# Feed-forward blocks with second buffers, sums over two rows on VectorE, and LoRA products on 32-row groups of the array

## The chip, the cores and the metric

The kernel runs on one core of a Trainium2 chip. The metric is the time of one execution on the device in microseconds; three runs of a kernel are given by their median.

## The reference

Inputs are `x` (16 x 100 x 256) and a context (16 x 1444 x 256), all fp32. The layer is cross-attention and then a feed-forward part with LoRA experts, each behind a layer norm and with a residual.

- Attention: 1600 queries, all batches together, against 23104 keys, 16 heads of 16. Queries, keys, values and the softmax are rounded to 8-bit steps.
- Feed-forward, per token, with 8 experts (`E`), top 2 of a softmax router, rank 16 (`R`), hidden width 1024 (`FF`):

```
base = x @ W1 + b1
l1[e] = (x @ A1[e].T) @ B1[e].T * 2
a[e]  = gelu(base + l1[e])
ca[e] = a[e] * combine[e]
out   = (sum_e ca[e]) @ W2 + sum_e combine[e] * b2 + sum_e ((ca[e] @ A2[e].T) @ B2[e].T * 2)
```

All eight experts are computed for all tokens; `combine` is zero for six of them.

## The kernel before

The program has three stages. The first projects and quantizes keys, values and queries. The second, the attention loop, runs over 16 heads x 4 blocks of 400 queries x 3 bodies of 60 key tiles; scores, exponentials, row sums and value products go round TensorE, ScalarE and GpSimd, while VectorE takes maxima for the next block. The third, in `act_after`, `dve_after`, `pe_after` and `pool_after`, is the attention output projection, layer norm, router and feed-forward part. Each engine runs its own instructions in the order written and waits for semaphores of the others; there is no planner. SyncE issues nearly all transfers in one queue, in order: before the second stage it loads the weights of the third (`load_ffn`, lines 897 to 916), then the keys and values of the next bodies.

Between the stages GpSimd, in order, clears tiles, makes `sel_e` (one row of ones for each expert) and `mask_d` (line 1084: 32 selections that give a column for each expert with +1 on its 16 rows and -1 on those of the expert before), then fills `K3`, `y` and `xh`, for which TensorE and ScalarE wait.

The third stage works in columns of tokens: 128 hidden features on the partitions, one block of 400 tokens (`QB`) on the columns. Hidden rows `f` are 8 (`FC`), and an item is one pair (f, e): 64 items a block. Two rows `f` go together, the two items of one expert behind each other. For an item

- TensorE adds the LoRA product to what lies in a PSUM bank (line 693). The bank holds `base` and the product of the expert before; `t1d[:, e]`, all 128 LoRA rows under the mask of `e`, adds expert `e` and takes away `e - 1`. It therefore waits for the GELU of the item before in the same bank.
- ScalarE takes the GELU into `act_a`, a ring of four (line 476).
- VectorE multiplies it by `combB[:, e]`, the combine weights spread over the partitions, into `act_c`, a ring of 16 (line 583).
- GpSimd adds it to `mix[:, f]` (lines 438, 442).
- After eight items TensorE multiplies them by A2 into `T2`, in four 32-column groups of the array (`t2_batch`, line 663).

The four blocks are a hardware loop. Each one begins with the first LoRA product `t1` (line 671), eight masked copies of it (572), eight spread products with `sel_e` (677) and their copies (471), and ends with the output rows: for each of four batches 8 products of `mix` with W2, 2 for LoRA, 1 for b2 (lines 704 to 707), a sum with `x1`, and a store. The first LoRA product of the next block waits for `block_done`.

Layer norm (lines 504 to 522) and the router work on all 16 batches at a time. The scaling of the attention output (line 489) stands behind the wait for `x`.

## Time and profile before

| | |
|---|---|
| median of 3 runs | 8455.56 us (8446.69 to 8458.61) |
| profiled execution | 8446.47 us, span 8444.7 us |
| TensorE busy | 7981.2 us (95%) |
| VectorE busy | 6720.7 us (80%) |
| ScalarE busy | 5409.1 us (64%) |
| GpSimd busy | 5195.9 us (62%) |
| mean granted TensorE clock | 0.974 of 2.4 GHz |

PE is TensorE's products, PEld its weight loads, DVE VectorE, ACT ScalarE, POOL GpSimd, SP SyncE. The granted clock has two levels, 0.50 (1.2 GHz) and 1.00 (2.4 GHz); a stretch with both shows a mean. An fp32 product appears as two records. Products are pipelined, so where they follow each other the distance of their starts is what counts.

### The profile page before, as it was taken

What the parts mean: (1) busy time and instruction counts of PE and PEld (TensorE: products, weight loads), DVE (VectorE), ACT (ScalarE), POOL (GpSimd) and SP (SyncE); (2) the same over time, 40 slices, a digit from 0 to 9 for tenths busy, and PEclk for the clock granted to TensorE, in tenths of its full rate; (3) what the DMA queues carried; (4) which work ended last, traced back from release to release, by engine and by line L of the source; (5) the groups of instructions that cost most, each with busy time, mean ns of one, the idle gap of its engine ahead of it and who ended that gap; (6) DMA issues with size and microseconds to landing.
All of it is one profiled execution on the core that took longest, in us unless ns stands there. A gap on an engine that the chain in (4) does not pass through costs nothing.

```text
span 8444.7 us, 192076 instructions
## 1 busy us (share of the span) xinstructions
PE 7981.2 (95%) x60567; PEld 2495.3 (30%) x60567; DVE 6720.7 (80%) x6600; ACT 5409.1 (64%) x12187; POOL 5195.9 (62%) x3573
## 2 busy tenths in 40 slices
PE   7956999999999999999999999999999999999688
PEld 4511222222222222222222222222222222222343
DVE  8986888888888888888888888888888878888666
ACT  2314777777777777777777777777777777777233
POOL 5756666666666666666666666666666666666356
PEclk9968999999999999999999999999999999999789
DMA  5664020202020201111110202020202020200000
GB/s 161 209 209 92 24 38 23 39 19 44 17 45 15 46 17 40 23 37 25 32 30 25 38 25 37 23 39 20 42 19 44 14 47 16 42 19 25 10 4 4
DMA packets 324035, 354.05 MB, mean 42 GB/s; under 512 B 66273, under 2 KB 306349, under 8 KB 315373
## 3 DMA queue, kind: packets, MB, share of 16 engines
q1 hardware_dynamic: 323106, 343.01, 17.4%
q8 instruction: 462, 7.57, 0.4%
q14 instruction: 425, 3.47, 0.2%
q10 hardware_dynamic: 42, 0.00, 0.0%
HBM read 264.31 MB, written 78.41 MB: 41 GB/s over the span
## 4 chain that ended last, share of the span: by engine, by line
PE 87%; issue 4%; DVE 2%; POOL 2%; ACT 2%; DMA 1%; SPq 1%; ACTq 0%; DVEq 0%; POOLq 0%
PE psum L1522 30%; PE psum L1492 26%; PE psum L1433 17%; PE psum L1502 6%; PE psum L1403 3%; ACT y L1197 2%; POOL mix L442 1%; DVE act_c L583 1%; PE psum L704 1%; DMA v_int<-vo 1%; PE psum L1484 1%; PE psum L1567 1%; PE psum L1415 1%; PE psum L677 1%; PE psum L1391 0%
## 5 line engine op out<-in xcount | busy, mean ns | idle before, releaser
L1306 DVE TENSOR_REDUCE mpart<-psum 128x1 f32<-128x978 f32 (+1 forms) x5095 | 5775.9, 1172 | 1322.1 <-PE psum L1433 1258.3
L1197 ACT ACTIVATE y<-psum 128x400 f32<-128x400 f32 x11520 | 4995.2, 506 | 1892.7 <-PE psum L1522 1814.5
L1113 POOL TENSOR_SCALAR xh<-y 128x1600 f16<-128x1600 f32 x2880 | 4398.0, 1527 | 2613.5 <-PE psum L1502 1754.8
L1522 PE MATMUL psum<-QT,K 99*128 99x400 bf16 x11520 | 2991.8, 339 | 111.4 <-ACT yx L1181 69.1
L1492 PE MATMUL psum<-y,ones 128*17 128x400 f32 x23048 | 2528.5, 506 | 0.0
L1433 PE MATMUL psum<-K,QS 48*128 48x489 bf16 x8464 | 1481.9, 380 | 88.6 <-DVE mpart L1306 34.4
L1522 PEld LDWEIGHTS psum<-QT,K 99*128 99x128 bf16 x11520 | 798.7, 97 | 2413.4 <-ACT y L1197 1700.2
L1502 PE MATMUL psum<-xh,vwin 128*16 128x400 f16 x11528 | 1017.1, 334 | 0.5 <-POOL xh L1113 0.5
L1433 PEld LDWEIGHTS psum<-K,QS 48*128 48x128 bf16 x8464 | 372.0, 93 | 1091.7 <-issue 867.3
L1492 PEld LDWEIGHTS psum<-y,ones 128*17 128x17 f32 x23048 | 401.5, 95 | 760.8 <-issue 760.5
L1502 PEld LDWEIGHTS psum<-xh,vwin 128*16 128x16 f16 x11528 | 321.6, 90 | 620.9 <-issue 364.8
L583 DVE TENSOR_TENSOR act_c<-act_a,combB 128x400 f32<-128x400 f32 x256 | 314.4, 1301 | 55.7 <-ACT act_a L476 55.7
L1403 PE MATMUL psum<-wkv,srcT 128*128 128x512 f32 x736 | 323.9, 593 | 0.0
L442 POOL TENSOR_TENSOR mix<-mix,act_c 128x400 f32<-128x400 f32 x224 | 294.4, 1350 | 2.9 <-DVE act_c L583 2.9
L476 ACT ACTIVATE act_a<-psum,b1c 128x400 f32<-128x400 f32 x256 | 152.2, 594 | 166.2 <-PE psum L693 102.0
L693 PE MATMUL psum<-t1d,b1T 128*128 128x400 f32 x512 | 216.2, 531 | 18.7 <-ACT act_a L476 17.0
L438 POOL TENSOR_SCALAR mix<-act_c 128x400 f32<-128x400 f32 x32 | 24.1, 764 | 271.5 <-DVE act_c L583 271.5
L1403 PEld LDWEIGHTS psum<-wkv,srcT 128*128 128x128 f32 x736 | 136.5, 191 | 154.2 <-issue 154.2
L1032 POOL TENSOR_TENSOR kq<-kv,kinv 128x256 f32<-128x256 f32 x200 | 118.1, 622 | 89.6 <-DVE kinv L1253 89.6
L1433 PE MATMUL psum<-K,QL 48*128 48x489 bf16 x910 | 163.4, 379 | 3.3 <-DVE mpart L1306 2.8
L1144 ACT ACTIVATE part<-rest 128x1024 bf16<-128x1024 f32 x50 | 52.9, 1058 | 168.0 <-DVE rest L1264 168.0
L1064 POOL TENSOR_TENSOR vo<-vin,vinv 128x5120 f16<-128x5120 f32 x9 | 98.6, 10963 | 84.4 <-DMA v_int<-vo 49.2
(188 smaller groups left out, 2421.7 us busy)
## 6 DMA issues: line engine op xcount, KB each, us to landing
K<-kT_parts SPq DMA_DIRECT2D x288, 240.0 KB, 8.2
vwin<-v_int SPq DMA_DIRECT2D x579, 80.0 KB, 1.9
K1X<-kT_parts SPq DMA_DIRECT2D x772, 45.8 KB
kT_parts<-part SPq DMA_DIRECT2D x135, 256.0 KB, 2.9
src<-in_ctx_dram SPq DMA_DIRECT2D x46, 512.0 KB, 4.3
v_float<-kv SPq DMA_DIRECT2D x45, 512.0 KB, 4.9
vin<-v_float SPq DMA_DIRECT2D x9, 2560.0 KB, 15.4
K<-kT_parts SPq DMA_DIRECT2D x32, 450.9 KB
```

What stands on the lines that cost most here:

```text
L442: pool.tensor_tensor(mix[:, f, :], mix[:, f, :], act_c[:, i % CR, :], ALU.add).then_inc(mixed, 1)
L476: act.activation(act_a[:, i % AR, :], psum[:, bank, 0:QB], ACT.Gelu_apprx_tanh, bias=b1c[:, f:f + 1])\
L583: dve.tensor_tensor(act_c[:, i % CR, :], act_a[:, i % AR, :], combB[:, e, :], ALU.mult)\
L693: pe.matmul(psum[:, bank, 0:QB], b1T[:, f * P:(f + 1) * P], t1d[:, e, :], start=False, stop=True, skip_group_check=True).then_inc(p_ready, 1)
L1113: pool.tensor_scalar(xh[:, g % YR, :, :], y[:, g % YR, :, :], INT_STEP, 0.0, ALU.mult, ALU.add)\
L1197: act.activation(y[:, s % YR, j, :], s2_bank(GT * s + j), ACT.Exp).then_inc(exp_done, 1)
L1306: dve.tensor_reduce(mpart[:, t, column], buf[:, :, 0:CHALF], AX.XY, ALU.max).then_inc(s1_free, 1)
L1403: last = pe.matmul(kv_psum(t)[:, 0:width], srcT[:, k.r, c, t * P:(t + 1) * P], w, start=(c == 0), stop=(c == DC - 1))
L1433: last = pe.matmul(buf[:, k, 0:CHALF], tile[top:end, :], keys[top:end, :], start=True, stop=True)
L1492: last = pe.matmul(ACC[32 * j:32 * j + HD + 1, :], ones[:], y[:, g % YR, j, :], start=(start and j > 0), stop=True, skip_group_check=True)
L1502: last = pe.matmul(ACC[32 * j:32 * j + HD, :], vwin[:, g % GROUPS // 5, GT * (g % 5) + j, :], xh[:, g % YR, j, :], start=False, stop=True, ...
L1522: pe.matmul(s2_bank(t), K3[0:MROW, c * REGION + t * P:c * REGION + (t + 1) * P], queries, start=True, stop=True).then_inc(s2_ready, 1)
```

## The change

- Pairs of rows run with a skew: step `s` of a pair holds expert `s` of the first row and expert `s - 1` of the second, nine steps (`SKEW`). The two LoRA products of a step lie in different 32-row groups of the array: `a1X` and `b1X` hold, for each expert, 32 rows with its own A1 and B1 and, negated, those of the expert before, so one 32-row product adds the one and takes away the other. `t1d`, `mask_d` and GpSimd's selections go; `b1n` is loaded in 15 transfers instead of 8.
- VectorE multiplies the two items of a step in one instruction of 800 columns, and adds them to `mix` itself, two rows at a time; GpSimd has no work in the third stage. `act_a` is a ring of 3 x 800 columns, `act_c` of 8 x 800.
- `combB`, `t1` and `mix` have two buffers; the blocks are written out one after the other instead of a loop. During the last pair of a block TensorE makes `t1` and the spreads of the next one; during the first three pairs of the next block it makes the output rows of the block before.
- Layer norm, transposes and router go by quarters. The scaling of the attention output stands in front of the wait for `x`. The weights' copies out of PSUM are all on ScalarE.
- The last result is stored in halves.

```diff
-ITEMS = FC * E
-BATCH_I = 8
-AR, CR = 4, 16
+PAIRS = FC // 2
+SKEW = E + 1
+AR, CR = 3, 8
+ROWS_AT = {(0, 6): 0, (1, 2): 1, (1, 6): 2, (2, 3): 3}
+RES_AT = (2, 7)
...
+        def members(s):
+            return [(f2, s - f2) for f2 in range(2) if 0 <= s - f2 < E]
...
+            def product(b, p, s):
+                g = step_of(b, p, s)
+                dve.wait_ge(a_ready, items_until(b, p, s, 1))
+                if p == 0 and s == 0:
+                    dve.wait_ge(combB_ready, E // 2 * (b + 1))
+                if g >= CR:
+                    old = g - CR
+                    dve.wait_ge(t2_done_c, 2 * (old // SKEW) + (1 if old % SKEW < E // 2 else 2))
+                first, last = members(s)[0], members(s)[-1]
+                dve.tensor_tensor(act_c[:, g % CR, first[0]:last[0] + 1, :], act_a[:, g % AR, first[0]:last[0] + 1, :],
+                                  combB[:, b % 2, E - 1 - first[1]:E - last[1], :], ALU.mult).then_inc(c_made, 1)
...
+                if 2 < s < E:
+                    dve.wait_ge(mixed, added)
+                    dve.tensor_tensor(mix[:, b % 2, 2 * p:2 * p + 2, :], mix[:, b % 2, 2 * p:2 * p + 2, :],
+                                      act_c[:, g % CR, :, :], ALU.add).then_inc(mixed, 1)
...
+            for b in range(BLOCKS):
+                for p in range(PAIRS):
+                    for s in range(SKEW):
+                        for f2, e in members(s):
+                            if e >= 1:
+                                pe.wait_ge(a_ready, items_until(b, p, s - 1, f2))
+                            g = slice(32 * (e % 4), 32 * (e % 4) + 32)
+                            pe.matmul(psum[:, bank_of(p, f2), 0:QB], b1X[g, e // 4, (2 * p + f2) * P:(2 * p + f2 + 1) * P],
+                                      t1[g, b % 2, e // 4, :], start=False, stop=True, skip_group_check=True)\
+                                .then_inc(p_ready, 1)
+                        if s == 2 and (b or p):
+                            t2_batch(b if p else b - 1, p - 1 if p else PAIRS - 1, 1)
+                        if s in (3, 4) and (b < BLOCKS - 1 or p < PAIRS - 1):
+                            P1 = PAIRS * b + p + 1
+                            if P1 >= 2:
+                                pe.wait_ge(a_ready, 2 * E * (P1 - 1))
+                            up(P1 // PAIRS, P1 % PAIRS, s - 3)
+                        if b >= 1 and (p, s) in ROWS_AT:
+                            if ROWS_AT[p, s] == 0:
+                                pe.wait_ge(mixed, mixed_by(b))
+                                pe.wait_ge(t2_copied, b)
+                                pe.wait_ge(combB_ready, E // 2 * (b + 1))
+                            rows(b - 1, ROWS_AT[p, s])
+                        if s == 6:
+                            t2_batch(b, p, 0)
+                        if b < BLOCKS - 1 and p == PAIRS - 1:
+                            if s == 0:
+                                pe.wait_ge(block_done, b)
+                                lora_in(b + 1)
+                            if s == 2:
+                                pe.wait_ge(t1_copied, b + 2)
+                            if 2 <= s <= 5:
+                                spread(b + 1, s - 2)
...
                     for e in range(E):
-                        sp.dma_start(b1n[:, :, e, :], B1[e].rearrange("(c p) r -> p c r", p=P)).then_inc(fw_in, 16)
+                        for half, to in enumerate((e + 1, e)):
+                            if to < E:
+                                sp.dma_start(b1n[:, :, to // 4, to % 4, half, :], B1[e].rearrange("(c p) r -> p c r", p=P))\
+                                    .then_inc(fw_in, 16)
...
-            seen = 2
-            for step, value in ((0, 1.0), (1, -1.0)):
-                for r in range(R):
-                    m = mask_d[:, step:E]
-                    pool.affine_select(out=m, in_=m, compare_op=ALU.not_equal, fill=value, base=-r,
-                                       pattern=[[-R, E - step]], channel_multiplier=1).then_inc(f_zero, 1)
-                    seen += 1
-                    pool.wait_ge(f_zero, seen)
```

`up` is W1's two products into a bank, `lora_in` four products into `t1`'s banks, `spread` two products with `sel_e`, `rows` the eleven products of one batch.

## Rows read from the trace of the kernel before

**Rows 1.** Busy time by stage, all engines; columns are named in the first line.
```profile
core 0: us, PE busy (x) PEld busy (x) DVE busy (x) ACT busy (x) POOL busy (x), PEclk, DMA share, GB/s
...
708.00:7825.00 7117.00, 6985.02 (x56912) 2001.53 (x56912) 5771.15 (x5568) 5059.15 (x11715) 4431.70 (x2944) 1.00 0.15 30
7825.00:7933.00 108.00, 46.05 (x238) 38.23 (x238) 47.65 (x61) 12.91 (x16) 0.00 (x0) 0.62 0.07 16
7933.00:8061.00 128.00, 115.73 (x396) 51.78 (x396) 83.49 (x73) 45.44 (x76) 79.33 (x64) 0.88 0.00 1
```

**Rows 2.** Chain that ended last, two blocks' ends: start us, us, what.
```profile
8061.13 1.24 DVE res L587
...
8186.56 1.24 DVE res L587
```

**Rows 3.** Groups by line, 7700 to 8445 us: xcount, then busy us, mean ns, then idle.
```profile
L583 DVE TENSOR_TENSOR act_c<-act_a,combB 128x400 f32<-128x400 f32 x256 | 314.4, 1301 | 55.7 <-ACT act_a L476 55.7
L442 POOL TENSOR_TENSOR mix<-mix,act_c 128x400 f32<-128x400 f32 x224 | 294.4, 1350 | 2.9 <-DVE act_c L583 2.9
```

**Rows 4.** In order of time, VectorE and ScalarE, item loop of block 1: start us, us.
```profile
8081.60 0.58 DVE L583 TENSOR_TENSOR act_c<-act_a,combB 128x400 f32<-128x400 f32 x1 [11.66 <-ACT act_a L476]
...
8086.03 1.27 ACT L476 ACTIVATE act_a<-psum,b1c 128x400 f32<-128x400 f32 x2 [0.36 <-PE psum L693]
```

**Rows 5.** In order of time and one tile's view, start of the attention loop.
```profile
682.94 2.20 POOL L1084 TENSOR_SCALAR_AFFINE_SELECT mask_d<-mask_d 128x8 f32<-128x8 f32 x7
...
693.82 9.69 POOL L1091 MEMSET K<- 3x11520 f32 x1 [0.16 <-POOL mask_d L1084]
...
721.71 9.13 SPq L911 DMA_DIRECT2D b1n<-in_L_ffn_B_dram  x8
...
748.91 0.38 SPq L850 DMA_DIRECT2D vwin<-v_int  x1
...
755.80 0.35 PE L1502 MATMUL psum<-xh,vwin 128*16 128x400 f16 x4
...
DMA to landing us min/median/max: 1.8/2.0/3.0
```

**Rows 6.** In order of time, attention output to logits.
```profile
7840.66 5.46 DVE L489 TENSOR_TENSOR attn<-O,vscale 100x256 f32<-100x256 f32 x16 [13.89 <-DMA x<-in_x_dram]
...
7876.13 4.42 DVE L507 TENSOR_REDUCE st2n<-x 100x16 f32<-100x4096 f32 x1
...
7908.34 10.72 PE L641 MATMUL psum<-wr,hT 128*100 128x8 f32 x64
...
7919.10 0.29 DVE L540 TENSOR_TENSOR lg<-psum,br_r 100x128 f32<-100x128 f32 x1 [19.77 <-PE psum L641]
```

**Rows 7.** In order of time, set-up of block 0.
```profile
7931.58 1.49 ACT L463 ACTIVATE combT<-psum 8x1600 f32<-8x1600 f32 x1 [11.20 <-PE psum L647]
...
7951.30 1.54 PE L693 MATMUL psum<-t1d,b1T 128*128 128x400 f32 x2
...
7952.87 0.59 ACT L476 ACTIVATE act_a<-psum,b1c 128x400 f32<-128x400 f32 x1 [3.15 <-PE psum L693]
```

**Rows 8.** In order of time, TensorE, block 1.
```profile
8095.18 1.54 PE L663 MATMUL psum<-act_c,a2T 128*16 128x400 f32 x16
8096.64 1.61 PE L689 MATMUL psum<-hT,w 128*128 x4
```

**Rows 9.** In order of time, TensorE, end of the last block.
```profile
8414.53 2.87 PE L663 MATMUL psum<-act_c,a2T 128*16 128x400 f32 x16 [4.83 <-DVE act_c L583]
...
8418.44 3.67 PE L704 MATMUL psum<-w,mix 128*100 128x256 f32 x16 [1.05 <-ACT t2s L480]
...
8423.51 3.70 PE L704 MATMUL psum<-w,mix 128*100 128x256 f32 x16
```

**Rows 10.** Busy time of shorter stretches, columns as in the first group.
```profile
8066.00:8076.00 10.00, 10.00 (x16) 4.65 (x14) 3.94 (x8) 4.70 (x8) 0.00 (x0) 0.50 0.00 0
8083.00:8158.00 75.00, 69.48 (x260) 26.00 (x258) 74.10 (x61) 37.24 (x63) 73.12 (x59) 1.00 0.00 0
```

More of the change, by code:

```diff
@@ L525, in dve_after @@
+            for b in range(BLOCKS):
+                center(b)
+                if b >= 1:
+                    scale(b - 1)
+            scale(BLOCKS - 1)
             n = 0
@@ new lines, in result @@
+            def result(b, first, end):
+                dve.wait_ge(rows_ready, BLOCKS * b + end)
+                dve.tensor_tensor(res[:, first:end, :],
+                                  psum[0:SEQ, 6 + first // 2:6 + end // 2, :].rearrange("p a (s n) -> p (a s) n", n=D),
+                                  x1[:, BLOCKS * b + first:BLOCKS * b + end, :], ALU.add).then_inc(block_done, 1)
+            for b in range(BLOCKS):
+                for p in range(PAIRS):
+                    for s in range(SKEW):
+                        product(b, p, s)
+                        if s >= 2:
+                            add_to_mix(b, p, s - 1)
+                        elif s == 0 and (b or p):
+                            add_to_mix(b if p else b - 1, p - 1 if p else PAIRS - 1, SKEW - 1)
+                        if b >= 1 and (p, s) == RES_AT:
+                            dve.wait_ge(out_stored, 16 * (b - 1))
+                            result(b - 1, 0, BLOCKS)
@@ L590, in pe_after @@
+            add_to_mix(BLOCKS - 1, PAIRS - 1, SKEW - 1)
+            dve.wait_ge(out_stored, 16 * (BLOCKS - 1))
+            for half in range(2):
+                result(BLOCKS - 1, 2 * half, 2 * half + 2)
         def pe_after(pe):
@@ L609, in pe_after @@
             pe.wait_ge(attn_ready, 1)
+            pe.wait_ge(w_ready, 7)
             for b in range(BLOCKS):
@@ L628, in pe_after, with router @@
                 last.then_inc(o_proj, 1)
-            pe.wait_ge(ln2_step, 9)
+            def router(b):
+                pe.wait_ge(hT_ready, b + 1)
+                for t in range(BLOCKS * b, BLOCKS * (b + 1)):
+                    for c in range(DC):
+                        last = pe.matmul(psum[0:SEQ, 4, t * E:(t + 1) * E], hT[:, c, t * SEQ:(t + 1) * SEQ], wr[:, c, :],
+                                         start=(c == 0), stop=(c == DC - 1), skip_group_check=True)
+                last.then_inc(logits, 1)
             for b in range(BLOCKS):
+                pe.wait_ge(h_made, b + 1)
                 if b >= 1:
@@ L649, in pe_after, with t2_batch @@
             pe.wait_ge(combT_ready, 1)
-            pe.sem_inc(c_made, AR)
-            pe.sem_inc(mixed, CR)
-            pe.sem_inc(t2_done_c, CR // BATCH_I)
-            def t2_batch(b, k):
-                pe.wait_ge(c_made, AR + ITEMS * b + BATCH_I * (k + 1))
-                if k == 0:
+            pe.wait_ge(t1_copied, 1)
+            spread(0, 0)
+            for f2 in range(2):
+                up(0, 0, f2)
+            for q in range(1, E // 2):
+                spread(0, q)
+            def t2_batch(b, p, half):
+                pe.wait_ge(c_made, step_of(b, p, E // 2 if half == 0 else E) + 1)
+                if p == 0 and half == 0:
@@ L658, in t2_batch @@
                     pe.wait_ge(t2_copied, b)
                 for f2 in range(2):
-                    for g in range(4):
-                        i = BATCH_I * k + 2 * g + f2
-                        f, e, _ = item(i)
-                        last = pe.matmul(psum[32 * g:32 * g + R, 4 + e // 4, 0:QB], a2T[:, f, e * R:(e + 1) * R],
-                                         act_c[:, i % CR, :], start=(f == 0), stop=(f == FC - 1), skip_group_check=True)
-                last.then_inc(t2_done_c, 1)
@@ L710, in build @@
+            t2_batch(BLOCKS - 1, PAIRS - 1, 1)
+            pe.wait_ge(block_done, BLOCKS - 1)
+            pe.wait_ge(mixed, mixed_by(BLOCKS))
+            pe.wait_ge(t2_copied, BLOCKS)
+            for s in range(BLOCKS):
+                rows(BLOCKS - 1, s)
         block = stack.enter_context(nc.Block())
@@ L995, in _ @@
             sp.dma_start(x1[:], x.rearrange("b s d -> s b d")).then_inc(x1_in, 16)
-            with sp.Fori(0, BLOCKS) as b:
+            rows_out = out.rearrange("b s d -> s b d")
+            for b in range(BLOCKS - 1):
                 sp.wait_ge(block_done, b + 1)
-                sp.dma_start(out.rearrange("b s d -> s b d")[:, ds(BLOCKS * b, BLOCKS), :], res[:]).then_inc(out_stored, 16)
-            sp.wait_ge(out_stored, 16 * BLOCKS)
+                sp.dma_start(rows_out[:, BLOCKS * b:BLOCKS * (b + 1), :], res[:]).then_inc(out_stored, 16)
+            for half in range(2):
+                first = BLOCKS * (BLOCKS - 1) + 2 * half
+                sp.wait_ge(block_done, BLOCKS + half)
+                sp.dma_start(rows_out[:, first:first + 2, :], res[:, 2 * half:2 * half + 2, :]).then_inc(out_stored, 16)
+            sp.wait_ge(out_stored, 16 * (BLOCKS + 1))
         @block.gpsimd
```

326 lines of the change are left out of this document (169 added, 157 removed).

## The prediction

> **What bounds the kernel now.** I read the table by stage first [rows 1]. The attention loop from 708 to 7825 us has TensorE busy 98% at the full clock, and the change leaves its instructions alone. What the change rewrites lies behind it: 108 us of attention output, layer norm and router (7825 to 7933), then four feed-forward blocks; the first, 128 us, stands for all, and the reader is to see in it that VectorE and GpSimd are both busy about 80 us and TensorE 116. The chain that ended last then shows how a block runs: result, first LoRA product, spread, item loop, 20 us of output rows, result, with nothing of the next block beside it; the results of two blocks lie 125.4 us apart [rows 2]. The groups by line [rows 3] give the item loop's limit: VectorE's product of 400 columns takes 1301 ns on average beside GpSimd's sums of 1350 ns, though the same product takes 0.58 us while GpSimd is idle or only starting [rows 4]. 64 items at 1.3 us are the 80 us. Where VectorE isn't in the way, a pair of items takes 1.63 us on ScalarE [rows 4]: two GELUs (1.27) and TensorE's answer (0.36).
>
> **The change, part by part.** Times are sums against the profiled execution, 8446.5 us, 1.8 over its span; the median of the runs shown is 9 us above it, which I add at the end.
>
> *Attention loop.* Two edits touch its start. GpSimd loses 32 mask selections and a clear, which stand in front of the fills that TensorE and ScalarE wait for: 682.94 to 693.82, 10.9 us [rows 5]. SyncE gains 7 loads of B1 (15 for 8) at 9.13 / 8 = 1.14 us, 8.0 us, in front of everything it loads for the second body. Its first load of values was issued at 748.91 and takes 2.0 us to land; TensorE used it at 755.80 [rows 5]. Now it lands at 758.9, when an earlier start would want it at 744.9: TensorE waits and the stage ends about 3 us later. Ends: -10.9 (the loads keep up) and +8. I take +3. The extra bytes of B1's tile and the small clear behind the ring's fill (0.2 us) I put at nothing; all later loads wait for TensorE's progress, not for SyncE.
>
> *Layer norm and router.* VectorE waited for x until 7840.66 before it scaled the attention output (5.46 us) and added the bias (4.42) [rows 6]. The scaling now comes first, under the load, so the bias sum ends at 7840.7 + 4.4 = 7845.1. Then work by quarters: per quarter one residual sum (1.23; the result's, of the same 1024 columns, takes 1.24 [rows 2]), four passes that took 4.42 for 4096 columns (1.22 each for 1024, with the overhead that the result's shows), small ones of 0.17, 0.17 and 0.25, a last pass of 1.22, and 0.4 of gaps: 8.3 us, four times 33 us, to 7878. TensorE's projections stay ahead of that: it was busy 46 us of this stage's 108 and ScalarE, which takes over the weights' copies, 13 [rows 1]. Behind the last quarter are one set of transposes (1.6), one copy (0.84), a quarter of the router's 10.7 us: logits at 7883.5, where they were at 7919.1 [rows 6]. Gain 35.6 us; ends 25 and 38. First LoRA products of block 0 hide under the router's small VectorE steps (7919 to 7929).
>
> *Set-up of block 0.* From the end of combT's copy to the first GELU were 19.8 us (7931.58 + 1.49 to 7952.87 [rows 7]). Now: two spread products (2.7 at the slow clock), four of W1 (5.3), then three times two spreads (2.7) and a copy (0.84, and 0.25 of wait), the last followed by LoRA (1.57 to its GELU) and the table load: about 21.7. Loss 2 us; VectorE's eight masked copies and combS go, which were hidden anyway.
>
> *Item loop.* GpSimd falls silent. VectorE per pair of rows: products 2 x 0.58 + 7 x 1.0 (800 columns: 0.58 and 400 more columns, at the 1.08 ns that 4.42 us for 4096 give [rows 6]), sums 4 x 0.58 + 5 x 1.0, together 15.5 us, 62 a block. Beside it stands the loop of TensorE and ScalarE, in order on TensorE. A step with nothing else costs 1.65, the 1.63 and a little. A batch for T2 takes 1.54 [rows 8], and TensorE is free for it 0.2 us before the next GELU ends: +1.3. W1 for the next pair is put behind steps 3 and 4 (1.33 each); both LoRA products are then due at once, on different 32-row groups and banks, and run together: 2.3 a step. The last step of a pair and the first of the next make one. Per pair of rows: 2.9 + 2.3 + 2.3 + 1.65 + 2.9 + 3 x 1.65 = 17.1 us, above VectorE's 15.5, whose ring of three covers the rest. A block has 68.4 of it; output rows of the block before add 5.1 us four times (8418.44 to 8423.51 [rows 9]), which nothing covers; spread and first LoRA products for the next add 7.6, and the copies on ScalarE hide in TensorE's time. Blocks: 76, 96.4, 96.4, 88.8, in all 357.6 from first GELU to last product, where it was 461.6 (7952.87 to 8414.5). Gain 104 at the full clock. ScalarE's eight table loads of 1.28 become a few.
>
> *End.* T2, its copy and 20 us of rows behind the last product stay (8414.5 to 8444.7); the result in halves gives 0.5. VectorE has only one sum behind the last product.
>
> *Sum at the full clock*: -3 + 35.6 - 2 + 104 + 0.5 - 1 (last sum) = 134 us.
>
> *The clock.* No row shows a 32-row product. The nearest: 8-row spreads ran back to back for 10 us at the 1.2 GHz level, busy 10.00 of 10 us, without its rising; behind them came 128-row products, and in the item loop that they begin the clock was 2.4 GHz throughout, for 75 us [rows 10]. Between T2's second batch and the next pair's first one the new order has three steps of 32-row products alone. If such products count like the 8-row ones, the clock falls once in each of the 16 pairs of rows. At the slow level a step costs 1.57 + 0.59 + 0.06 = 2.2 us [rows 7], a T2 batch 2.87 [rows 9]: 2 x 0.57 + 1.33 = 2.5 us a pair, if T2 and W1 bring it back at once, 4.3 if it takes one W1 group more. I take 2.5: 40 us. Lower end 0, upper end the slow clock nearly throughout, below.
>
> The Trainium skill (TensorE: Matmul & The Clock Gate, "What's actually happening") has the clock follow how busy TensorE has been and does not speak of rows; by that the sum is the 134 us. The 8-row spreads, busy throughout and slow, do not agree.
>
> *Changing the array's split.* LoRA products use 32-row groups, T2 32-column groups, W1 and the rows the whole array: some 180 changes. In the trace, T2's sixteen passes start at 8095.18 and W1's follow 1.46 later, for 1.33 of streaming [rows 8], so a change costs 0 to 0.13 us, 0 to 23 us in all. I take 0. The Trainium skill (TensorEngine Tiling, "Key Properties") says that a change of tiling mode drains the engine; that speaks against this change, and the row allows it the 23 us at most.
>
> **Forecast**: 134 - 40 = 94 us: 8446.5 - 94 = 8352.5, and 9 to the median's level: 8361.
>
> **Rivals.**
> 1. *The clock holds.* Gain 134, time 8322. For it: the loop before never fell in 75 us [rows 10], and W1, T2 and rows are full-height work in every pair. Against it: the spreads.
> 2. *The pairs don't run together, or each change of split costs.* Two due products then take 1.33 in line: +0.65 in two steps of each pair of rows, 21 us, and up to 23 for the changes. With or without the clock's fall: 8365 to 8405. For it: nothing in the trace has two products of different rows and 128 columns each in fp32; against it: T2's eight products in four column groups stream in 1.54.
> 3. *Slower than before: 32-row products leave the clock low.* Every step 2.2, T2 +2.8, W1 2.67 with its LoRA pair 1.33 (4.1): 26.9 us per pair of rows, rows of output 10.2 four times, spreads and first LoRA 16: blocks 124, 164, 164, 148 = 600, against 357.6. Fully slow the kernel takes 8322 + 242 = 8564. It decides from 134 / 242 = 55% of the blocks at the slow level. Against it: 128-row runs of over 5 us recur three or four times a block, and at the end of the last block two batches of rows, 5.07 us apart with passes of 3.67 and 3.70, ran at the full clock although T2's passes just before them took 2.87, at the slow one [rows 9].
> 4. *The gain goes to VectorE.* If its 800-column operations took 2 x 0.58, a pair is 17.4 and the loop is even; that changes 5 us at most and has no case of its own.
>
> **How the numbers follow.** Forecast 0.42; clock holds 0.35; rival 2 0.16; rival 3 0.07, of which 0.05 slower by over 0.2% (17 us; less can't be told from no change) and 0.01 within it. Faster 0.93, same 0.02, slower 0.05. The range: from 8305 (clock holds, start 10.9 early) to 8435, which leaves out rival 3's worse part. Around the forecast alone 8330 to 8395.
>
> **What would show it.** Results 95 to 105 us apart with output rows inside the next block's items; VectorE products of 800 columns at 1.0 us; steps of 1.65; the clock's share between 0.7 and 0.9 in the blocks; logits near 7886; a wait of about 14 us near 745 us for the values. Wrong: steps over 2 us at the full clock, LoRA pairs in line, blocks over 115 us, or a different time from 708 to 7825.

## The result, and the profile after

The changed kernel takes 8419.2 us, median of 6 runs (8411.06 to 8423.4), where the one before, in runs beside it, takes 8452.2 (8446.69 to 8458.61). The ratio is 0.996, 95% interval 0.9951 to 0.997: 33 us faster, about a third of the 94 us forecast. The profiled execution takes 8421.2 us, 1.8 over its span, where the forecast for it was 8352.5. The missing 69 us are the subject of what follows.

The profiled executions also say where the gain lies: their spans are 25.3 us apart (8444.7 and 8419.4). The first GELU comes 27.4 us earlier (7925.5 for 7952.87 [rows 7]); from there to T2's last batch the kernel before takes 461.6 us and the one after 463.2. So in these executions the four blocks with their item loop, which the change rewrites most, gained nothing, and all of the gain stands ahead of them.

The busy time by stage of the kernel after comes first, with the columns of [rows 1]: the attention loop, attention output to first GELU, the four blocks between their first GELUs, and the end.

```profile
698.00:7830.00 7132.00, 6992.34 (x56905) 2000.53 (x56905) 5769.01 (x5568) 5058.10 (x11712) 4431.63 (x2944) 1.00 0.15 30
7830.00:7925.00 95.00, 65.99 (x284) 46.57 (x280) 49.07 (x83) 21.47 (x30) 0.00 (x0) 0.69 0.08 19
7925.00:8029.60 104.60, 87.98 (x296) 31.34 (x296) 55.13 (x69) 38.61 (x70) 0.00 (x0) 0.70 0.00 0
8029.60:8152.30 122.70, 104.56 (x400) 44.52 (x400) 58.31 (x74) 38.88 (x71) 0.00 (x0) 0.79 0.01 4
8152.30:8275.20 122.90, 104.47 (x400) 44.45 (x400) 58.32 (x74) 38.89 (x71) 0.00 (x0) 0.79 0.01 4
8275.20:8387.20 112.00, 96.32 (x366) 40.38 (x366) 57.68 (x74) 34.80 (x65) 0.00 (x0) 0.76 0.02 4
8387.20:8419.40 32.20, 25.97 (x104) 16.12 (x104) 4.25 (x7) 1.43 (x2) 0.00 (x0) 0.83 0.05 13
```

GpSimd stands still in the blocks and VectorE is busy for half of each, as the change says. But the blocks take 104.6, 122.7, 122.9 and 112 us, where I had 76, 96.4, 96.4 and 88.8 at the full clock, and the granted clock is 0.70 to 0.79. The results of two blocks lie 122.9 us apart, against 125.4 before [rows 2] (chain that ended last; start us, us, what):

```profile
8118.18 1.15 DVE res L651
...
8241.12 1.15 DVE res L651
```

The groups by line from 7900 us on answer to [rows 3] (xcount, then busy us, mean ns, then idle and its releaser):

```profile
L809 PE MATMUL psum<-t,b1X 32*128 32x400 f32 x512 | 178.3, 693 | 58.1 <-ACT act_a L499 58.1
L499 ACT ACTIVATE act_a<-psum,b1c 128x400 f32<-128x400 f32 x256 | 138.6, 591 | 311.1 <-PE psum L809 310.0
L621 DVE TENSOR_TENSOR act_c<-act_a,combB 128x800 f32<-128x800 f32 x112 | 111.0, 991 | 231.1 <-ACT act_a L499 230.7
L644 DVE TENSOR_TENSOR mix<-mix,act_c 128x800 f32<-128x800 f32 x80 | 78.7, 984 | 0.0
```

VectorE's product of 800 columns takes 991 ns, less than 400 columns took before; it now waits 231 us for ScalarE, and ScalarE waits 310 us for the LoRA products (L809). The limit has gone to the loop of TensorE and ScalarE. How one pair of hidden rows gives way to the next there is seen in order of time on TensorE (start us, us, xcount, idle before):

```profile
8046.69 1.42 PE L809 MATMUL psum<-t,b1X 32*128 32x400 f32 x4 [0.74 <-ACT act_a L499]
8048.04 3.70 PE L792 MATMUL psum<-w,mix 128*100 128x256 f32 x16
...
8053.13 1.54 PE L782 MATMUL psum<-act_c,a2T 128*16 128x400 f32 x16
8054.60 0.94 PE L809 MATMUL psum<-t,b1X 32*128 32x400 f32 x4
8056.76 0.94 PE L809 MATMUL psum<-t,b1X 32*128 32x400 f32 x4 [1.22 <-ACT act_a L499]
8058.93 0.94 PE L809 MATMUL psum<-t,b1X 32*128 32x400 f32 x4 [1.22 <-ACT act_a L499]
8060.60 2.18 PE L809 MATMUL psum<-t,b1X 32*128 32x400 f32 x4 [0.74 <-ACT act_a L499]
8062.71 2.87 PE L782 MATMUL psum<-act_c,a2T 128*16 128x400 f32 x16
8065.51 4.39 PE L792 MATMUL psum<-w,mix 128*100 128x256 f32 x16
```

Each product has two passes, so x4 are two products; 0.94 us for both says that they run together. Between T2's two batches (L782) stand four groups of LoRA products and nothing else. The second group holds the last product of the old pair and the first of the new one. The steps that end and begin at it are 2.16 us long, with a wait of 1.22 in place of 0.74. The reason is in ScalarE's rows (an x2 is two GELUs):

```profile
8055.63 1.08 ACT L499 ACTIVATE act_a<-psum,b1c 128x400 f32<-128x400 f32 x2 [6.83 <-PE psum L809]
...
8059.96 1.08 ACT L499 ACTIVATE act_a<-psum,b1c 128x400 f32<-128x400 f32 x2 [1.08 <-PE psum L809]
```

The group at 8056.76 starts when both GELUs of 8055.63 are done, since it waits for the second; the one at 8060.60 starts 0.64 us into 8059.96, behind the first. By this fourth group the clock has gone to the 1.2 GHz level: the same products take 2.18 us, T2 2.87 in place of 1.54. In these stretches of 2 us (columns of [rows 1]) it falls, stays low through the T2 batch, and comes back to 2.4 GHz during the output rows behind it:

```profile
8058.00:8060.00 2.00, 0.94 (x4) 0.30 (x4) 2.00 (x4) 0.92 (x3) 0.00 (x0) 1.00 0.00 0
8060.00:8062.00 2.00, 1.40 (x4) 0.98 (x4) 1.93 (x4) 1.04 (x2) 0.00 (x0) 0.53 0.00 0
8062.00:8064.00 2.00, 2.00 (x11) 0.32 (x12) 0.55 (x2) 1.08 (x2) 0.00 (x0) 0.50 0.00 0
8066.00:8068.00 2.00, 2.00 (x8) 1.44 (x7) 0.00 (x0) 0.00 (x0) 0.00 (x0) 0.76 0.00 0
```

### The profile page after: what moved, and what is told of

Read it like the earlier page. It is cut to its first block, busy times and chain, and to the rows that moved or that the text cites. A ratio compares the mean times of both kernels' runs of the same rounds, so it can differ in the third digit from the quotient of the medians.

```text
span 8419.4 us, 190427 instructions
## 1 busy us (share of the span) xinstructions
PE 7975.0 (95%) x60591; PEld 2478.3 (29%) x60591; DVE 6615.0 (79%) x6619; ACT 5389.5 (64%) x12176; POOL 4872.0 (58%) x3285
## 4 chain that ended last, share of the span: by engine, by line
PE 88%; issue 3%; ACT 3%; DVE 2%; SPq 2%; POOL 1%; DMA 1%; ACTq 0%; DVEq 0%; POOLq 0%
PE psum L1653 29%; PE psum L1623 26%; PE psum L1564 17%; PE psum L1633 6%; PE psum L1534 2%; PE psum L809 2%; ACT y L1328 2%; PE psum L782 1%; PE psum L792 1%; PE psum L756 1%; ACT act_a L499 1%; DMA v_int<-vo 1%; PE psum L1615 1%; PE psum L1698 1%; POOL kq L1179 1%
## 5 line engine op out<-in xcount | busy, mean ns | idle before, releaser
L621 DVE TENSOR_TENSOR act_c<-act_a,combB 128x800 f32<-128x800 f32 (+1 forms) x144 | 129.2, 897 | 256.3 <-ACT act_a L499 255.8
L809 PE MATMUL psum<-t,b1X 32*128 32x400 f32 x512 | 178.3, 693 | 58.1 <-ACT act_a L499 58.1
L1564 PE MATMUL psum<-K1X,QX 48*128 48x489 bf16 x768 | 146.6, 377 | 0.0
L1179 POOL TENSOR_TENSOR kq<-kq,kscale 128x1024 f32<-128x1024 f32 x50 | 96.8, 1935 | 71.4 <-DVE kq L1402 65.0
```

The costliest lines, as they stand in the source:

```text
L621: dve.tensor_tensor(act_c[:, g % CR, first[0]:last[0] + 1, :], act_a[:, g % AR, first[0]:last[0] + 1, :], combB[:, b % 2, E - 1 - first[1] ...
L809: pe.matmul(psum[:, bank_of(p, f2), 0:QB], b1X[g, e // 4, (2 * p + f2) * P:(2 * p + f2 + 1) * P], t1[g, b % 2, e // 4, :], start=False, st ...
L1179: pool.tensor_tensor(kq[:, k.r, :, :], kq[:, k.r, :, :], kscale[:, k.r, :].unsqueeze(2).to_broadcast([P, TPS * H, HD]), ALU.mult)\
L1564: last = pe.matmul(buf[:, k, 0:CHALF], tile[top:end, :], keys[top:end, :], start=True, stop=True)
```

## The experiments

Each kernel was timed beside the kernel before. "Loop" is the time from the first GELU to the end of the last LoRA product in the profiled execution: 461.7 us in the kernel after, at a mean granted clock of 0.76.

### probe: 32-row products by themselves

Its own kernel: fp32 products of 400 columns in stretches, with twenty 128-row products ahead of each. `prod(first row, rows, bank)`:

```
for n in range(32):  prod(0, 32, 0)                       # one row group
for n in range(64):  prod(32 * (n % 2), 32, n % 2)        # two groups
for n in range(120): prod(32 * (n % 4), 32, n % 4)        # four groups
for n in range(32):  prod(0, 8, 0)
for n in range(32):  pe.matmul(..., z, ...)               # 128 rows, weights zero
for n in range(20):  two 32-row products, two GELUs, each waits for the last
for n in range(20):  two 128-row products, two GELUs, likewise
```

> A kernel of its own: TensorE alone runs fp32 products of 400 columns without waits, in stretches of one kind, each behind 20 products of 128 rows (13.3 us at the full clock): 32 rows in one row group; 32 rows turn about in two groups; in four groups; 64, 96 and 8 rows; 128 rows with zero weights; one 128-row product to one pair of 32-row products, and one to three pairs; the 16-column form of T2. At the end twenty steps of two products and two GELUs that wait for each other, once with 32 rows and once with 128. Theory 'height' (the clock follows how much of the array's rows works): the 32-row and 8-row stretches fall to 0.5 although TensorE is busy throughout, 128 and 96 rows stay at 1.0, and in the steps with GELUs the 32-row ones run at 0.5 and the 128-row ones at 1.0. Rival 'idle' (only TensorE's idle time counts): every back-to-back stretch stays at 1.0, and both GELU stretches end alike. Rival 'data': only the zero-weight stretch falls. Two groups: if their products run together, 64 take 21 us at the full clock instead of 43.

Measured, in that order (columns as in [rows 1], without VectorE, which has no work):

```profile
22.00:27.50 5.50, 5.50 (x18) 3.01 (x17) 0.00 (x0) 0.00 (x0) 1.00 0.00 0
27.50:58.90 31.40, 31.40 (x49) 15.23 (x47) 0.00 (x0) 0.00 (x0) 0.50 0.00 1
73.90:95.60 21.70, 21.70 (x130) 12.19 (x129) 0.00 (x0) 0.00 (x0) 1.00 0.00 1
109.20:129.60 20.40, 20.40 (x242) 12.24 (x241) 0.00 (x0) 0.00 (x0) 1.00 0.01 2
218.70:251.30 32.60, 32.60 (x51) 15.77 (x49) 0.00 (x0) 0.00 (x0) 0.50 0.00 1
267.20:288.90 21.70, 21.70 (x66) 12.34 (x65) 0.00 (x0) 0.00 (x0) 1.00 0.00 0
420.10:466.50 46.40, 29.73 (x73) 8.58 (x69) 15.27 (x34) 0.00 (x0) 0.50 0.00 0
480.00:527.30 47.30, 35.40 (x90) 15.07 (x88) 20.17 (x40) 0.00 (x0) 1.00 0.00 1
```

One group of 32 rows, and one of 8, brought the clock to 0.50 though TensorE was busy throughout (first two rows, and 218.7). Two groups at once held it, 64 products in 21.7 us; four groups did 120 in 20.4. 64 and 96 rows in one stream, and one 128-row product to one or to three pairs of 32-row products, all back to back, held it as well (1.00 from 142.5 to 216 us and from 300 to 416). Zero weights over 128 rows held it too, so it isn't the data. Held up by GELUs, as in the loop, two 32-row products a step lost the clock and two 128-row ones kept it. TensorE was busy 29.73 of 46.4 us in the one and 35.40 of 47.3 in the other. So the 32-row pairs kept it back to back and lost it with these waits between them: in these stretches rows and waits both count.

### full_height and one_group: the same loop with more rows, and with one group

The first reads all 128 rows of B1 and of the first LoRA's result for every expert (its sums hold the other experts' shares too), the second takes row group 0 for every expert (its LoRA terms are those of other experts).

```
-  pe.matmul(..., b1X[g, e // 4, ...], t1[g, b % 2, e // 4, :], ...)
+  pe.matmul(..., b1X[:, e // 4, ...], t1[:, b % 2, e // 4, :], ...)   # full_height
-  g = slice(32 * (e % 4), 32 * (e % 4) + 32)
+  g = slice(0, 32)                                                    # one_group
```

> The changed kernel with each LoRA product over all 128 rows of its half instead of its 32-row group (so it adds other experts' rows too, and its output is not the reference's). Theory 'height': the clock stays at 1.0 in the item loop (0.76 as changed), a step without extra work takes 1.65 instead of up to 2.9, the two products of a step run in line (1.33), a block falls from 123 to about 105 us, the kernel from 8419 to about 8350. Rival 'idle': the clock still falls between the steps, and products in line add 0.67 us to two or three steps of each pair of rows: 8440 to 8460.

> The changed kernel with both LoRA products of a step in the first 32-row group (wrong rows of t1, so its output is not the reference's). It takes away that they run together and leaves their height. If the pairs' running together is worth what the steps show (both due in about five of eight steps, 0.67 us at the full and 1.33 at the slow clock), a pair of rows grows by 4 to 5 us and the kernel by 60 to 80, to about 8490. If it is worth nothing (they seldom run together), 8419. The clock stays at or below 0.76 under theory 'height', since a single 32-row product is no taller.

full_height: 8381.65 us, ratio 0.9901 (0.9885 to 0.9918); loop 403.5 at a clock of 0.99. one_group: 8530.5 us, ratio 1.0082 (1.0065 to 1.0099); loop 552.1 at 0.70. Most of one block of each (result to result they are 109.4 and 144.5 us):

```profile
8115.00:8224.00 109.00, 100.73 (x400) 49.36 (x400) 57.97 (x74) 42.07 (x70) 0.00 (x0) 1.00 0.02 4
```

```profile
8180.00:8321.00 141.00, 133.02 (x396) 57.86 (x394) 56.00 (x70) 42.00 (x70) 0.00 (x0) 0.74 0.00 0
```

Products that no longer run together cost TensorE time (two of them 1.4 us for 0.94), and still the full-height loop is 58 us shorter than that of the kernel after: the clock was worth more than the pairing. In full_height and one_group alike the two products of a step run in line, and only the rows differ: their loops are 149 us apart. With neither the pairing nor the rows, the kernel is slower than before. The kernels' times were forecast less well than the clock: 8350 for full_height (about 20 of the missing 32 us came ahead of the first GELU, at 7945.7 us here and 7925.5 in the kernel after) and 8490 for one_group, whose loop grew by 90 us where I had 60 to 80.

### late_loads: the feed-forward loads behind the fifteenth head

```
-            for third in range(3):
-                load_ffn(third)
             with sp.Fori(0, H - 1) as h:
                 ...
+            for third in range(3):
+                load_ffn(third)
             with sp.Fori(0, 2) as b:
                 block(H - 1, b, True)
```

> The changed kernel with all loads of the feed-forward weights (the 15 of B1 among them) moved from the start of the attention loop to the last head. As changed, TensorE waited 9.7 us at 745 us for the first values of the second body, which stand behind those loads. Theory: that wait goes, its slow clock (14 us) too, and the earlier start of the loop (about 10 us, from the mask selections that went) is kept: the loop ends 13 to 18 us earlier, 8402 to 8406. Rival: other loads of the first head are late in its place, then 8415 or more.

Measured 8427.22 us, ratio 0.9953 (0.9936 to 0.9969), not the 8402 to 8406 of the theory. The wait for the values, TensorE's only long one at the loop's start in the kernel after,

```profile
745.25 0.87 PE L1623 MATMUL psum<-y,ones 128*17 128x400 f32 x8
755.86 0.51 PE L1633 MATMUL psum<-xh,vwin 128*16 128x400 f16 x4 [9.74 <-DMA vwin<-v_int]
```

is gone, and the first block of the loop takes 113.0 us where it took 127.6 (busy rows of 699.1 to 812.1 and of 698.1 to 825.7 us):

```profile
699.10:812.10 113.00, 110.85 (x889) 31.31 (x889) 90.89 (x89) 79.23 (x184) 69.24 (x46) 0.98 0.22 34
```

```profile
698.10:825.70 127.60, 115.87 (x889) 31.40 (x889) 90.93 (x89) 79.45 (x185) 69.24 (x46) 0.91 0.36 63
```

The rest of the loop took 22 us longer in this profiled execution (its last `y` came at 7836.3 us, 7827.4 after), and full_height and one_group, which leave the loop as it is, had the same long loops on this chip. So the 14.6 us at the start are shown, but what they are worth to the whole kernel isn't: its interval and that of the change overlap. The last `y` decides it no better: on this chip it came at 7836.3 us with the late loads and at 7848.2 and 7849.7 without (full_height, one_group), on the chip of the next three runs at 7833.5 and 7829.1 with them (rows64, rows64_swap) and at 7829.2 without (pool_sums).

### pool_sums: the sums back on GpSimd

```
-                            add_to_mix(b, p, s - 1)
+                    dve.wait_ge(mixed, sums_until(later))
+        def pool_after(pool):
...
+                pool.wait_ge(c_made, g + 1)
+                    pool.tensor_tensor(mix[:, b % 2, 2 * p:2 * p + 2, :], mix[:, b % 2, 2 * p:2 * p + 2, :],
+                                      act_c[:, g % CR, :, :], ALU.add).then_inc(mixed, 1)
```

> The kernel after with the sums over experts given back to GpSimd, which has no work in the item loop, in the two-row form. This undoes 'all sums on VectorE' alone. Theory A (the item loop is bound by the chain of LoRA product and GELU at a TensorE clock that falls to 0.50 for half of it, VectorE is busy 231 of 464 us and never last): the sums' place is worth nothing, 8405 to 8430 us, the loop 455 to 470 us. Rival B (GpSimd and VectorE slow one another: the 800-column product grows from 0.99 us towards 1.5 us or more and the ring of activations becomes the bound): the loop grows past 480 us, the kernel to 8440 us or more.

Measured 8418.5 us, ratio 0.9962 (0.9946 to 0.9977), loop 452.4:

```profile
L472 POOL TENSOR_TENSOR mix<-mix,act_c 128x800 f32<-128x800 f32 x80 | 152.4, 1905 | 177.5 <-DVE act_c L657 177.0
L657 DVE TENSOR_TENSOR act_c<-act_a,combB 128x800 f32<-128x800 f32 x112 | 140.2, 1254 | 268.4 <-ACT act_a L535 261.3 <-POOL mix L472 5.8 <-POOL mix L461 1.1
```

The product does grow, 991 to 1254 ns, beside sums of 1905. The Trainium skill (Advanced Engine Details and Errata, "Mode Summary") has the second SBUF port of VectorE shared with GpSimd, and its two-port instructions and GpSimd's in each other's way; the trace agrees that the two slow each other, but not that this product is one of those instructions. But VectorE waits 261 us for ScalarE either way. With TensorE and ScalarE as the limit, putting the sums on VectorE bought nothing (0.9962 against 0.996, theory A).

### rows64 and rows64_swap: 64-row products, then another order at the change of a pair

rows64 (with the late loads) keeps two copies of B1, each with every other expert's 32 rows set to zero, and lays the two experts of a step on different halves of the array:

```
+            return e // 4, e % 2, e // 2 % 2       # half of B1, 64-row group g, copy h
+            a, g, h = place(e)
+            w = (b1Y, b1Z)[h][64 * g:64 * g + 64, a, :]
```

rows64_swap also issues the new pair's first product and GELU ahead of the old pair's last:

```
+            if s == SKEW - 1 and (b, p) != (BLOCKS - 1, PAIRS - 1):
+                return [(b + (p + 1) // PAIRS, (p + 1) % PAIRS, 0, 0, 0)] + own
```

> The kernel after with the feed-forward loads moved behind the fifteenth head (as in late_loads) and each LoRA product on 64 rows of the array in place of 32: the 32 rows of its expert beside 32 rows of zero weights (two copies of B1, each with the other experts' rows set to zero), experts placed so that the two products of a step lie on different halves of the array. Outputs are the reference's. Theory A (TensorE's clock falls in the item loop because its LoRA products keep only a quarter or half of the array's rows busy): with 64 + 64 rows busy in the same time as 32 + 32 the granted clock stays at 1.00 for nearly all of the loop as it did in full_height (9.5 us low of 404.9), while the two products still run together, so the loop falls below full_height's 404.9 us, to 360 to 400 us; whole kernel 8345 to 8390 us. Rival B (it is the gaps between products, the busy share of the engine, that lets the clock fall, whatever the rows): the loop stays at about 0.76 mean clock and 450 to 463 us, whole kernel 8410 to 8430. Rival C (products on halves of 64 rows run one after the other): two products take 1.4 us as with full height, loop 400 to 410 us at full clock, 8375 to 8395.

> rows64, and at each change of a pair of hidden rows the first product and GELU of the new pair are issued ahead of the last ones of the old pair. Theory: in the kernel after, the first step behind the change waits for the second of two GELUs and takes 2.16 us at full clock where others take 1.65; with the order turned round it waits for the first, about 0.5 us less, and the last step of a pair no longer stands alone: 0.5 to 1 us for each of 15 changes, 8 to 16 us off rows64's loop and as much off the kernel. Rival: TensorE's own work (T2 batches, W1 products, rows of the result) fills those places, so the chain of GELUs isn't the bound there and the time stays within 3 us of rows64.

rows64: 8382.2 us, ratio 0.9914 (0.99 to 0.9928), loop 423.9 at 0.87. rows64_swap: 8346.1 us, ratio 0.9871 (0.9856 to 0.9886), loop 388.5 at 0.92. rows64's products still run in pairs (x4 in 0.94 us), so rival C is out; the loop is 38 us shorter than after at a clock that is higher, but not held: theory A is right in direction, and its loop of 400 at most was missed by 24. The order was worth 36 us more, where I expected 8 to 16; the clock rose with it, from 0.87 to 0.92.

```profile
8107.00:8222.00 115.00, 96.47 (x400) 40.87 (x398) 57.71 (x73) 38.81 (x70) 0.00 (x0) 0.88 0.01 4
```

```profile
8090.00:8195.00 105.00, 92.63 (x401) 41.67 (x400) 57.04 (x73) 38.80 (x70) 0.00 (x0) 0.94 0.02 4
```

### swap32 and spread32: the order alone, then the rows of the result spread out

swap32 is the same order with 32-row products; spread32 adds the spreading:

```
-ROWS_AT = {(0, 6): 0, (1, 2): 1, (1, 6): 2, (2, 3): 3}
+ROWS_AT = [(0, 5), (0, 7), (0, 8), (1, 1), (1, 2), (1, 5), (1, 6), (1, 7), (1, 8), (2, 1), (2, 2), (2, 5)]
...
+                        if (b, p) == (BLOCKS - 1, PAIRS - 1) and s >= 1:
+                            rows(b, (s - 1) // 2, 3 * ((s - 1) % 2), 3 * ((s - 1) % 2) + 3, False)
```

Each row of the result is cut into three pieces (four hidden rows, four more, the rest) for the pairs (p, s) listed, and the last block's first six hidden rows are taken in its last pair. In spread32, two rows of the last block share a PSUM bank, and rows 0 and 2 lose the share of their first six hidden rows; spread32b gives each row its own bank, with the same work otherwise. (The Trainium skill, PSUM — Partial Sum Buffer, "The four PSUM rules", has the first product of a sum clear the marks of what is written in the whole 2 KiB bank, so that the next product of another sum there overwrites instead of adding; no profile row here shows it.)

> The kernel after (32-row products, late loads) with only the order at the changes of a pair turned round, as in rows64_swap. Theory: the step behind each change is 0.5 us shorter at full clock and about 1 us shorter at half clock, and the LoRA-only end of a pair is shorter, so less time for the clock to fall in; rows64 gained 35 us by it (loop 423.9 to 388.5); here 15 to 40 us, loop 420 to 445 us, kernel 8380 to 8405. Rival: at 32 rows the clock is low there whatever the order, and TensorE's slow products (1.75 us for a pair at half clock) bound the step themselves: less than 8 us.

> swap32 with the rows of the result cut into 12 pieces that stand in the steps which hold nothing else but LoRA products, and the first six of eight hidden rows of the last block's result moved into its last pair of rows. Theory A (the clock falls where 32-row products stand alone for long): full-height work every few steps keeps it at 1.00 for more of the loop, mean clock from about 0.8 to 0.85 or more, and the tail behind the last LoRA product falls from about 31 us by 10 to 12 us: 20 to 35 us less than swap32. Rival B (rows count over a long time, not the length of a stretch): the mean clock stays within 0.03 of swap32's and only the tail's 10 to 12 us are won.

> spread32 with each row of the last block's result in a PSUM bank of its own (6, 7, 0 and 1), since in spread32 two rows shared a bank and the first product of the second reset the first. Outputs are the reference's. The same work at the same places otherwise: theory, the clock in the loop and the tail are spread32's (loop 377 us, result 17.8 us behind the last LoRA product), kernel 8318 to 8338 us, 0.984 to 0.9875 of before. Rival: the last block's rows now touch banks 0 and 1 and wait for GELUs of the pair before, which costs 2 us or more in the last pair.

swap32: 8389.8 us, ratio 0.9919 (0.9898 to 0.9941), loop 442.8 at 0.75. spread32: 8330.9, ratio 0.9857 (0.984 to 0.9873), loop 377.1 at 0.87. spread32b: 8322.9, ratio 0.9848 (0.9835 to 0.9862), loop 383.6. One block of swap32, then one of spread32b:

```profile
8102.00:8225.00 123.00, 110.00 (x400) 46.57 (x400) 57.91 (x75) 38.99 (x70) 0.00 (x0) 0.74 0.01 4
```

```profile
8093.00:8191.00 98.00, 90.07 (x400) 38.52 (x398) 57.45 (x72) 38.80 (x70) 0.00 (x0) 0.88 0.02 5
```

The same 400 passes, 32 rows as before, and 24 us less from result to result (122.9 and 99.0): so the bare stretches count at fixed rows (theory A of spread32), and rival B is out. The clock isn't all of it. Over the whole loop TensorE is busy 392.7 of 442.8 us in swap32 and 347.6 of 383.6 in spread32b: 45 of the 59 us are busy time, and 14 are idle time that the pieces now fill. The kernel came down by 59 us from swap32 to spread32, more than the 20 to 35 of theory A. Two cautions: swap32's four runs lie between 8369.7 and 8406.4 us and the profiled one took 8401.1, so its loop is longer than its median's; and spread32b's profiled run is the slowest of its five. Its loop is 6.5 us above spread32's, 6.4 of them ahead of the second block's result (8190.2 and 8179.7), so its rival, waits in the last pair, did not show, and the reason is open. In swap32 the order took a step out of each change of a pair (7.91 us from T2 to T2, 9.58 after, the last step at the slow clock in both): three groups with one wait of 1.22 in place of four with two, as its rows show,

```profile
8067.82 1.54 PE L797 MATMUL psum<-act_c,a2T 128*16 128x400 f32 x16
8069.28 0.95 PE L824 MATMUL psum<-t,b1X 32*128 32x400 f32 x6
8071.45 1.42 PE L824 MATMUL psum<-t,b1X 32*128 32x400 f32 x6 [1.22 <-ACT act_a L514]
8073.63 2.17 PE L824 MATMUL psum<-t,b1X 32*128 32x400 f32 x4 [0.76 <-ACT act_a L514]
8075.73 2.87 PE L797 MATMUL psum<-act_c,a2T 128*16 128x400 f32 x16
```

but its middle blocks stay at 123 us: with steps fewer and the same bare stretches, the clock fell to 0.74 there and took the gain back. One wait of 1.22 stayed, where I had said that the step behind the change would wait for the first GELU; the gain is the step.

### spread_rows and spread_rowsb: both, with 64 rows

The spreading of spread32 in rows64_swap (spread_rows, with the same two rows of the last block incomplete), and with banks of their own (spread_rowsb).

> rows64_swap (64-row products, order turned round) with the same spreading of the result's rows and the same six of eight hidden rows taken out of the tail. Theory: clock from 0.92 to 0.97 or more in the loop, 5 to 15 us; tail from 31 to about 20 us; kernel 8318 to 8332 us. Rival: the pieces stand between a GELU and the product that waits for it and lengthen each step by what they take, so that only the tail is won: 8333 to 8338 us.

> The same with 64-row products. Theory A (with full-height work every few steps the clock holds whatever the rows of the LoRA products): within 5 us of spread32b. Rival (64 rows still hold the clock better): 5 us or more faster than spread32b; their profiled loops so far are 372.5 and 377.1 us. Kernel 8315 to 8335 us.

spread_rows: 8326.2 us, ratio 0.9849 (0.9833 to 0.9866), loop 372.5. spread_rowsb: 8315.6 us, ratio 0.9842 (0.9829 to 0.9856), loop 372.6 at 0.93. The clock did not rise to the 0.97 of spread_rows' theory (0.92 in rows64_swap), and TensorE's busy time in the loop is nearly the same, 342.8 us in rows64_swap and 341.1 in spread_rowsb. With 64 rows nearly all that the loop gained, 14 of 16 us, is idle time that the pieces fill:

```profile
8073.00:8171.00 98.00, 90.49 (x401) 38.57 (x400) 58.07 (x73) 38.75 (x70) 0.00 (x0) 0.93 0.02 5
```

It is the fastest kernel of this case, 135 us under the 8450.9 of before beside it. It lies 7 us under spread32b, more than the 5 of theory A, and four of its five runs (8313.2 to 8317.3, the fifth 8322.4) lie below all five of spread32b (8319.4 to 8333.3); but the ratios' intervals overlap. 64 rows still hold the clock better (0.93, and 0.88 in spread32b's block), and what is left of it in the kernel's time is a few us, not settled. Its tail and spread32b's, last LoRA product to end, is 17.8 us, where the kernel after needs 32.

## Why the prediction was wrong

*Direction and limit: right.* The change is faster, GpSimd's silence brings VectorE's product to 0.99 us for 800 columns (forecast 1.0), pairs of LoRA products run together, and no time is visible for the array's changed split (T2 to the next pass 1.47 us, as [rows 8] had it).

*Attention loop: +3 forecast, about +5 measured.* The first `y` comes 12.3 us earlier (698.1 for 710.4), and the values are used at 755.86, where they were at 755.80 [rows 5] and I had 758.9: the seven loads ate all of the earlier start, and no more. The wait was 9.74 us for the 14 forecast. The last `y` comes 5.4 us later (7827.4 for 7822.0), so that shift arose behind this place and not by the loads; in the other runs the last `y` comes between 7823.7 and 7849.7, and I can't tell it from that scatter. That the term came out near is luck.

*Layer norm and router: forecast logits at 7886.5 with the later start, measured 7891.9.* Half of the difference is the loop's. VectorE's four quarters took 31.7 us from 7850.7 (forecast 33). Behind the last of them stood the router of two quarters, 9.5 us to the logits for my 5.1. The gain against [rows 6] is 27 us, 33 without the loop's shift, for the 35.6 forecast. It is the part of the forecast that came true, and it carries the whole result.

*Set-up of block 0:* the first GELU at 7925.5, where the sum has 7922; that is the router again.

*Item loop: this is the step that failed.* Forecast 357.6 + 40 = 397.6 us, measured 461.7 (463.2 up to T2's last batch, where the 461.6 of before end): 64 of the 69 us. Two of its terms were too small, the clock's by far the more.

1. The clock, "I take 2.5: 40 us". The mechanism that I named, the clock falling behind a few steps of 32-row products alone, is what the trace shows; its size was wrong. Less the 16 us of point 2 the loop would be 374 at the full clock, so the clock cost the other 88, 5.5 us a pair. I had priced two slow steps and one slow T2 batch. In the rows below, in a pair without output rows, all four groups between the T2 batches run at the slow clock, and so do T2's second batch (2.87 us) and the first two of W1's products behind it (3.04 us for 1.61). From this first batch to the next pair's, at 7993.45, are 26.0 us, for 17.1 + 2.5. My own second figure, 4.3 "if it takes one W1 group more", was the nearer one. The price of a slow step was low as well: with two products it is 2.4 us (7975.67 to 7978.11), and 2.9 where it waits for the second GELU, not 2.2:

```profile
7967.46 2.44 PE L782 MATMUL psum<-act_c,a2T 128*16 128x400 f32 x16
7969.82 1.70 PE L809 MATMUL psum<-t,b1X 32*128 32x400 f32 x4
7972.75 1.70 PE L809 MATMUL psum<-t,b1X 32*128 32x400 f32 x4 [1.22 <-ACT act_a L499]
7975.67 1.70 PE L809 MATMUL psum<-t,b1X 32*128 32x400 f32 x4 [1.22 <-ACT act_a L499]
7978.11 2.18 PE L809 MATMUL psum<-t,b1X 32*128 32x400 f32 x4 [0.74 <-ACT act_a L499]
7980.23 2.87 PE L782 MATMUL psum<-act_c,a2T 128*16 128x400 f32 x16
```

2. "The last step of a pair and the first of the next make one." They do, in the group at 8056.76, but I priced it and the next at 1.65 us. Each waits for the second of two GELUs and takes 2.16: 1.0 us too little in each of 15 changes, 16 us at the full clock. From T2's first batch to its second are 9.58 us (8053.13 to 8062.71), where 2.9 and three steps of 1.65 give 7.85; 1.0 of the difference are these two steps, and the rest is the last step at the slow clock, 2.11 us for the 1.35 of 8046.69 to 8048.04. swap32, in which the new pair's first product joins the group before, has 7.91.

The split of the 64 us is worked out from these steps and by difference, not measured alone. full_height speaks for it: at a clock of 0.99 its loop took 403.5 us, and 374 with the 21 us that my second rival gives for products in line make 395; 8 stay open. The two terms act on each other, since the order was worth 14 us of loop with 32 rows (456.6 in late_loads, 442.8 in swap32) and 35 with 64.

*End.* 30.8 us from the last T2 batch, where the sum has 30.2 - 0.5. That it is near comes of two errors that partly cancel: the first batch of output rows ran at the slow clock for part of its time (6.37 us, 3.67 in [rows 9]), and the rest, with the result in halves, took 2.1 less.

*The rivals.* "The clock holds" is refuted. "Slower than before" is in part what happened (0.76 mean, about half of the loop at the low level), but not beyond its deciding point; one_group, where the products run in line as well, is slower than before, at 1.0082. The pairs' rival is refuted by the 0.94 us, the fourth by VectorE's 0.99.

*The rule weighed.* The Trainium skill (TensorE: Matmul & The Clock Gate, "What's actually happening") has the clock follow how busy TensorE has been. In the probe TensorE was busy 31.4 of 31.4 us and at the 1.2 GHz level with one group of 32 rows, and at 2.4 with two. The measurement decides: the number of rows that work counts as well.

## What to carry to other kernels

Small products with waits between them leave TensorE's clock to become a term of the sum: price it by the schedule's bare stretches, not by an average. Work that has to be done on the full array anyway is best dealt out in small pieces to the steps that hold only small products: with 32 rows that brought a block from 122.9 to 99.0 us, most of it by the clock and some by filling waits, and the loop gained more than the change as a whole had. When two chains are staggered, write out which GELU each product waits for at the seams; half a microsecond too little at each of two steps appeared 15 times. And look where a gain lies before crediting the part that was meant to bring it: in the profiled executions the rewritten loop brought nothing, and layer norm and router by quarters ahead of it brought 27 us.

## What the runs showed of the hardware

- fp32 products of 32 rows in two row groups and two banks run together: 64 of them in 21.7 us, 120 in four groups in 20.4, and one group alone 32 in about 37 us with the clock at its low level for most of it (22.0 to 58.9 us).
- One stream of 64 or 96 rows back to back kept 2.4 GHz (142.5 to 216 us, 1.00); one of 32 or of 8 rows fell to 1.2 GHz with TensorE busy throughout (31.4 and 32.6 us at 0.50).
- 64-row products on the two halves run together as well: two in 0.94 us.
- Zero weights hold the clock as other weights do (267.2 to 288.9 us, 1.00).
